# Causal attention with two heads in the two partition halves, scores and maximum blocks issued in pairs

## The edit

Heads are laid out two by two: the even head of a pair in partitions 0 to 52, the odd one in 64 to 116, so a score matmul contracts 53 rows of one half and a maximum block 52. The operands of both buffers lie in the shared region (before, the second buffer lay over `xTh` and `xTl`), each load from HBM is split into two transfers, and three fills with constants become two. In the unit, two scores are issued one behind the other, then two maximum blocks: in the first 8 steps one pair of wide blocks a step, in the last 4 two pairs of narrow blocks a step. In a pair, the two blocks' first 512 columns come first, then their remaining columns, then the two masks. Blocks are taken in another order (`block_of`), with `place_of` for the column of the result.

```diff
-        qop = [by_chunk(att_part("qop", [P, QC * QH * 512], F16)), by_chunk(xTh[:].rearrange("p k c -> p (k c)"))]
-        kop = [by_chunk(att_part("kop", [P, QC * QH * 512], F16)), by_chunk(xTl[:].rearrange("p k c -> p (k c)"))]
+        qop = [by_chunk(att_part(f"qop{i}", [P, QC * QH // 2 * 512], F16)) for i in range(2)]
+        kop = [by_chunk(att_part(f"kop{i}", [P, QC * QH // 2 * 512], F16)) for i in range(2)]
...
-            sp.dma_start(op[par][0:KR, q, :, :], src[:, par * QH:(par + 1) * QH, :]).then_inc(done, 16)
+            for w in range(2):
+                heads = src[:, par * QH:(par + 1) * QH, :].rearrange("r (j w) n -> r w j n", w=2)
+                sp.dma_start(op[par][KP * w:KP * w + KR, q, :, :], heads[:, w, :, :]).then_inc(done, 16)
...
+        def half_of(j, n):
+            return slice(KP * (j % 2), KP * (j % 2) + n)
+
+        def pe_max_part(pe, u, par, v, q):
+
+            j, qt = block_of(v)
+            w = min(512, (qt + 1) * P - q * 512)
+            if q == 0:
+                pe.wait_ge(mx_done, MU * u + v + 1)
+            nc.tensor.matmul(mid[:, 2 * (v % 2) + q, 0:w],
+                             qop[par][half_of(j, KR), qt // GT, j // 2, (qt % GT) * P:(qt % GT + 1) * P],
+                             kop[par][half_of(j, KR), q, j // 2, 0:w], start=True, stop=False, skip_group_check=True)
+
+        def pe_max_mask(pe, v):
+            qt = block_of(v)[1]
+            nc.tensor.matmul(mid[:, 2 * (v % 2) + qt // 4, (qt % 4) * P:(qt % 4 + 1) * P], ident[:], masks[:, 0, :],
+                             start=False, stop=True, skip_group_check=True).then_inc(s_ready, 1)
...
+            rows_ = half_of(j, KR + 1)
             last = nc.tensor.matmul(bank[e % 2][:, c0:512],
-                                    kop[par][0:KM + 1, kt // GT, j, (kt % GT) * P:(kt % GT + 1) * P],
-                                    qop[par][0:KM + 1, qc, j, c0:512], start=True, stop=not diag,
+                                    kop[par][rows_, kt // GT, j // 2, (kt % GT) * P:(kt % GT + 1) * P],
+                                    qop[par][rows_, qc, j // 2, c0:512], start=True, stop=not diag,
                                     skip_group_check=True)
...
-                for j in range(QH):
-                    pe_scores(pe, u, par, s, j)
-                    for v in M_SLOTS.get(QH * s + j, ()) if nxt else ():
...
-                        pe_max_block(pe, u + 1, 1 - par, v)
+                for i in range(0, QH, 2):
+                    pe_scores(pe, u, par, s, i)
+                    pe_scores(pe, u, par, s, i + 1)
+                    if nxt:
+                        e = QH * s + i
...
+                        if e < 2 * HEAVY and e % 4 == 0:
+                            for q in range(2):
+                                for v in (e // 2, e // 2 + 1):
+                                    pe_max_part(pe, u + 1, 1 - par, v, q)
+                            for v in (e // 2, e // 2 + 1):
+                                pe_max_mask(pe, v)
+                        elif e >= 2 * HEAVY:
+                            for v in (e - HEAVY, e - HEAVY + 1):
+                                pe_max_part(pe, u + 1, 1 - par, v, 0)
+                            for v in (e - HEAVY, e - HEAVY + 1):
+                                pe_max_mask(pe, v)
```

More of the change, by code:

```diff
@@ L56 @@
 KR = 4 + 3 * DH
-KM = 96
+KP = P // 2
 QC = T // 512
@@ L235, in by_chunk @@
         def by_chunk(v):
-            return v.rearrange("p (q j c) -> p q j c", q=QC, j=QH)
-        qop = [by_chunk(att_part("qop", [P, QC * QH * 512], F16)), by_chunk(xTh[:].rearrange("p k c -> p (k c)"))]
-        kop = [by_chunk(att_part("kop", [P, QC * QH * 512], F16)), by_chunk(xTl[:].rearrange("p k c -> p (k c)"))]
+            return v.rearrange("p (q j c) -> p q j c", q=QC, j=QH // 2)
+        qop = [by_chunk(att_part(f"qop{i}", [P, QC * QH // 2 * 512], F16)) for i in range(2)]
+        kop = [by_chunk(att_part(f"kop{i}", [P, QC * QH // 2 * 512], F16)) for i in range(2)]
         vals = att_part("vals", [P, B * 2 * TT * HH * VW], F32)
@@ L1165, in block_kernel @@
         HEAVY = MU // QC
[L1166 to L1170, removed]
+        M_OUT = 2 * QH + HEAVY
         HALF = 4 * QC
@@ L1188, in pe_qkv_blocks @@
                 if v == 0:
-                    pe.wait_ge(op_in[0], 48)
+                    pe.wait_ge(op_in[0], 96)
                 if v == HEAVY:
-                    pe.wait_ge(ql_in[0], 16)
+                    pe.wait_ge(ql_in[0], 32)
                 pe_max_block(pe, 0, 0, v)
@@ L1291, in sp_load_lower @@
             sp_load(sp, i, par, 0, 0, ql_in[par])
+        ORDER = (0, 1, 2, 3)
         def block_of(v):
-            return v % HEAVY // GT, GT * (QC - 1 - v // HEAVY) + v % GT
-        def pe_max_block(pe, u, par, v):
[L1299 to L1308, removed]
+            if v < HEAVY:
+                w, i = 1 - v % 2, v // 2
+            else:
+                w, i = 1 - v % 2, (v - HEAVY) // 2
+            return 2 * (i // GT) + w, GT * (QC - 1 - v // HEAVY) + i % GT
@@ new lines, in place_of @@
+        def place_of(v):
+            j, qt = block_of(v)
+            return v // HEAVY * HEAVY + j % 2 * (HEAVY // 2) + j // 2 * GT + qt % GT
+        def half_of(j, n):
+            return slice(KP * (j % 2), KP * (j % 2) + n)
+        def pe_max_part(pe, u, par, v, q):
+            j, qt = block_of(v)
+            w = min(512, (qt + 1) * P - q * 512)
[4 more added lines that the diff above has]
+                             kop[par][half_of(j, KR), q, j // 2, 0:w], start=True, stop=False, skip_group_check=True)
@@ L1310, in dve_max_block @@
+        def pe_max_mask(pe, v):
+            qt = block_of(v)[1]
+            nc.tensor.matmul(mid[:, 2 * (v % 2) + qt // 4, (qt % 4) * P:(qt % 4 + 1) * P], ident[:], masks[:, 0, :],
+                             start=False, stop=True, skip_group_check=True).then_inc(s_ready, 1)
+        def pe_max_block(pe, u, par, v):
+            for q in range(block_of(v)[1] // GT + 1):
+                pe_max_part(pe, u, par, v, q)
+            pe_max_mask(pe, v)
         def dve_max_block(dve, u, v):
-            qt = block_of(v)[1]
+            qt, at = block_of(v)[1], place_of(v)
@@ L1312, in dve_max_block @@
             dve.wait_ge(s_ready, MU * u + v + 1)
             flat = mid[:, 2 * (v % 2):2 * (v % 2) + 2, :].rearrange("p a b -> p (a b)")
-            nc.vector.tensor_reduce(mxs[:, v:v + 1], flat[:, 0:(qt + 1) * P], AX.X, ALU.max).then_inc(mx_done, 1)
+            nc.vector.tensor_reduce(mxs[:, at:at + 1], flat[:, 0:(qt + 1) * P], AX.X, ALU.max).then_inc(mx_done, 1)
         def dve_max_end(dve, u, h):
@@ L1338, in sp_max_row, with pe_scores @@
             sp.wait_ge(mT_done, 2 * u + h + 1)
-            sp.dma_start(qop[par][KM:KM + 1, QC - 1 - h, :, :].rearrange("p j c -> p (j c)"),
-                         mT[:, par, h, :]).then_inc(m_in[par][h], 16)
-        def pe_scores(pe, u, par, s, j):
+            for w in range(2):
+                row = KP * w + KR
+                sp.dma_start(qop[par][row:row + 1, QC - 1 - h, :, :].rearrange("p j c -> p (j c)"),
+                             mT[w * (HEAVY // 2):(w + 1) * (HEAVY // 2), par, h, :]).then_inc(m_in[par][h], 16)
+        def pe_scores(pe, u, par, s, i):
             qc, kt = STEPS[s]
             c0 = span(s)
-            e = QH * s + j
+            e, j = QH * s + i, ORDER[i]
             pe.wait_ge(exp_done, QH * NS * u + e + 1)
             diag = kt >= 4 * qc
+            rows_ = half_of(j, KR + 1)
             last = nc.tensor.matmul(bank[e % 2][:, c0:512],
-                                    kop[par][0:KM + 1, kt // GT, j, (kt % GT) * P:(kt % GT + 1) * P],
-                                    qop[par][0:KM + 1, qc, j, c0:512], start=True, stop=not diag,
+                                    kop[par][rows_, kt // GT, j // 2, (kt % GT) * P:(kt % GT + 1) * P],
+                                    qop[par][rows_, qc, j // 2, c0:512], start=True, stop=not diag,
                                     skip_group_check=True)
@@ L1360, in act_exp @@
             act.wait_ge(pv_done, NS * u + s + 1)
-            for j in range(QH):
-                e = QH * s + j
+            for i, j in enumerate(ORDER):
+                e = QH * s + i
                 act.wait_ge(st_ready, QH * NS * u + e + 1)
@@ L1397, in dve_out, with pe_unit @@
                                     ALU.mult).then_inc(att_done, 1)
-        def pe_unit(pe, u, par, i, nxt=True, steps={}):
-            pe.wait_ge(m_in[par][0], 16 * (i + 1))
+        def pe_unit(pe, u, par, step, nxt=True, steps={}):
+            pe.wait_ge(m_in[par][0], 32 * (step + 1))
             for s in range(NS):
                 if s == HALF:
-                    pe.wait_ge(m_in[par][1], 16 * (i + 1))
-                for j in range(QH):
-                    pe_scores(pe, u, par, s, j)
-                    for v in M_SLOTS.get(QH * s + j, ()) if nxt else ():
[L1409 to L1412, removed]
```

(23 more changed lines are left out.)

## What the kernel has to compute

```python
def _L1_attn_ref(x, Wq, bq, Wk, bk, Wv, bv, Wo, bo):
    E, H, D = 256, 16, 16
    ...
    q = proj(Wq, bq); k = proj(Wk, bk); v = proj(Wv, bv)     # (B, H, S, D)
    scores = jnp.einsum('bhqd,bhkd->bhqk', q, k) / math.sqrt(D)
    scores = jnp.where(causal[None, None], -jnp.inf, scores)
    scores = scores + _alibi_bias(S)[None]
    probs = jax.nn.softmax(scores, axis=-1)
    out = jnp.einsum('bhqk,bhkd->bhqd', probs, v)
    out = out.transpose(0, 2, 1, 3).reshape(B, S, E)
    return out @ Wo.T + bo
```

## Where the time went without the edit

| | us |
|---|---|
| median of three runs | 1084.91 |
| profiled execution / its span | 1084.34 / 1082.3 |
| TensorE, VectorE, ScalarE busy in the span | 894.5, 691.2, 519.0 |
| score matmuls of attention, first to last start | 554.4 to 844.9 |
| 594.60 to 630.60, about one unit: TensorE, VectorE, ScalarE busy | 33.46, 25.25, 23.86 of 36.00 |
| all 384 exponentials; all 256 maximum reductions | 173.0; 188.5 |

### Its profile

How to read it: one execution, slowest core, us unless ns; L and a number is a source line. 1 busy time by engine, 2 the same in 40 slices (tenths; PEclk the granted TensorE clock), 3 DMA queues, 4 the chain that set the end, 5 groups by cost and what they waited for, 6 DMA issues and landing times.

```text
span 1082.3 us, 20070 instructions
## 1 busy us (share of the span) xinstructions
PE 894.5 (83%) x6656; PEld 522.9 (48%) x6656; DVE 691.2 (64%) x1573; ACT 519.0 (48%) x987; POOL 182.9 (17%) x173
## 2 busy tenths in 40 slices
PE   3976454997888999868769999999988678899996
PEld 1654232554556776444324334443433445577753
DVE  5577979555764444885757777777762758544456
ACT  5772213454434554225136766666665435255431
POOL 1011101003540002632010000000000036200074
PEclk8998666798999999979889999999999779899998
DMA  8425910000122442314221101100100012233343
GB/s 297 137 82 235 404 40 0 1 2 33 57 73 74 128 126 78 91 39 138 87 73 27 24 17 32 32 16 16 32 2 1 1 40 74 79 122 122 100 118 122
DMA packets 55914, 85.78 MB, mean 79 GB/s; under 512 B 7704, under 2 KB 44696, under 8 KB 55832
## 3 DMA queue, kind: packets, MB, share of 16 engines
q1 hardware_dynamic: 47296, 65.87, 18.8%
q0 software_dynamic: 6144, 16.79, 5.0%
q10 hardware_dynamic: 2400, 2.14, 0.6%
HBM read 39.88 MB, written 45.35 MB: 79 GB/s over the span
## 4 chain that ended last, share of the span: by engine, by line
PE 45%; issue 28%; DVE 11%; ACT 5%; POOL 5%; DMA 4%; SPq 1%; POOLq 0%; DVEq 0%; ACTq 0%
PE mid L599 7%; PE bank L1349 7%; PE ybank L1372 6%; PE mid L1305 5%; PE ybank L621 5%; PE mid L545 4%; ACT shared L1364 3%; POOL shared L1137 3%; PE bank L589 3%; PE ybank L562 2%; PE mid L610 2%; DVE x L1015 2%; POOL scratch_tokens L1129 1%; DMA shared<-scratch_operands 1%; DMA xTl<-scratch_operands 1%
## 5 line engine op out<-in xcount | busy, mean ns | idle before, releaser
L1314 DVE TENSOR_REDUCE mxs<-mid 128x1 f32<-128x768 f32 (+7 forms) x256 | 188.5, 756 | 73.1 <-PE mid L1307 69.2
L1364 ACT ACTIVATE shared<-bank 128x512 f32<-128x512 f32 (+3 forms) x384 | 173.0, 489 | 93.4 <-PE bank L1354 62.5
L1137 POOL DMA_INDIRECT shared<-scratch_outputs,shared x64 | 64.1, 1002 | 220.2 <-issue 122.9
L562 PE MATMUL ybank<-wh,shared 128*128 128x256 f16 (+1 forms) x384 | 72.2, 276 | 20.3 <-DVE shared L975 14.3
L1027 DVE SCALAR_TENSOR_TENSOR shared<-mid,shared 128x176 f32<-128x176 f32 x78 | 26.7, 342 | 93.7 <-ACT shared L767 93.7
L599 PE MATMUL mid<-wh,shared 128*128 x312 | 85.5, 322 | 0.0
L1120 POOL TENSOR_TENSOR rstd<-ve,mhalf 128x4 f32<-128x4 f32 x24 | 31.7, 1319 | 294.6 <-DVE ve L812 294.5
L1372 PE MATMUL ybank<-shared,hT 128*17 128x512 f32 (+3 forms) x768 | 79.3, 491 | 0.0
L750 ACT ACTIVATE shared<-mid 128x512 f32<-128x512 f32 (+1 forms) x48 | 28.5, 595 | 101.8 <-PE mid L545 101.8
L1129 POOL DMA_INDIRECT scratch_tokens<-stage,shared x64 | 65.2, 1018 | 52.1 <-DVE shared L904 34.6
L763 ACT COPY shared<-bank 128x512 f16<-128x512 f16 x78 | 45.6, 585 | 58.0 <-PE bank L589 57.8
(11 more groups left out here) (262 smaller groups left out, 2016.1 us busy)
## 6 DMA issues: line engine op xcount, KB each, us to landing
scratch_tokens<-stage SPq DMA_DIRECT2D x34, 512.0 KB, 5.2
stage<-in_w SPq DMA_DIRECT2D x20, 532.0 KB, 3.7
hT<-scratch_tokens SPq DMA_DIRECT2D x78, 128.0 KB, 2.1
scratch_outputs<-hT SPq DMA_DIRECT2D x78, 128.0 KB, 2.0
scratch_operands<-shared SPq DMA_DIRECT2D x48, 128.0 KB, 1.8
shared<-scratch_operands SPq DMA_DIRECT2D x16, 208.0 KB
x<-in_x ACTq DMA_DIRECT2D x4, 512.0 KB, 12.1
out_x<-x SPq DMA_DIRECT2D x4, 512.0 KB, 3.3
```

The source lines that it names most:

```text
L562: last = nc.tensor.matmul(ybank[:, t // 2, (t % 2) * D:(t % 2 + 1) * D], us[r_, q % 3, t * P:(t + 1) * P], ws[r_, O_SP + c * D:O_SP + (c + ...
L1137: nc.gpsimd.indirect_dma_start(got[:, g % 2, t, j, :], None, y_dram, bass.IndirectOffsetOnAxis(ap=gidx[:, j, g * GT + t:g * GT + t + 1], a ...
L1314: nc.vector.tensor_reduce(mxs[:, v:v + 1], flat[:, 0:(qt + 1) * P], AX.X, ALU.max).then_inc(mx_done, 1)
L1364: nc.scalar.activation(prob_t[:, s % 2, j, c0:512], bank[e % 2][:, c0:512], ACT.Exp, scale=1 / SS).then_inc(exp_done, 1)
```

## Expected

TensorE's program order was taken to bound attention; upper-half steps would fall from 3.09 to near 2.8 us, saving some 2.5 us a unit, about 18 us over 7 of 8 units: 1067 us, between 1049 and 1085.

## Measured

Run time went up by 7.1%.

The changed kernel takes 1162.03 us (median of 4 executions, 1153.70 to 1179.03), against 1083.07 us (1080.20 to 1084.96) for the kernel before in the same session: a ratio of 1.0706, with a 95% interval of 1.0632 to 1.0780. It is 7% slower, 79 us. The profiled execution of the changed kernel is its slowest, 1179.03 us, which the ratio leaves out, so its rows show the loss somewhat larger: its granted clock over the whole span was 0.837, that of the other three executions 0.854 to 0.862, and that of the kernel before 0.915.

A forecast was written before the change was run, and what follows sets the result against it.

The forecast's parts named there:

- forecast's rival: Attention: refill of paired maximum blocks stalls TensorE, scores behind starve ScalarE, lower busy share costs clock; about 1098 us, no chance given.
- TensorE set the pace: Attention, upper-half step: TensorE's program order gives 3.09 us; ScalarE needs 2.38, VectorE 2.36, and both wait for TensorE.
- the halves overlap: Matmuls in different partition halves should overlap: maximum blocks, a wide pair costing about one block; a pair's scores often not.
- a step of about 2.8 us instead of 3.09: Upper-half steps: TensorE leaves the path, ScalarE's loop is near 2.8 us; about 0.3 us saved a step.
- counted as nothing: Narrow blocks' steps: the pairing's gap eats what the overlap gives, so no gain or loss was counted.
- minus 2.5: One attention unit: 8 steps save some 2.5 us; over 7 of 8 units about 18 us.
- The sum for VectorE: Upper-half step, VectorE's loop: two reductions and a new gap, together near 2.7 us.
- the gap: VectorE's wait in an upper-half step because both blocks of a pair are refilled together, about 0.5 us.

## Review

### Why the prediction was wrong

The forecast was 1067 us, 16 to 18 us faster. The kernel became 79 us slower, 1162.03 us against 1083.07.

**The main cause is TensorE's clock.** Laying two heads into the two halves cut a score matmul from 97 rows of the array to 53 and a maximum block from 96 to 52. With that cut alone, without pairs or overlap, the old kernel took 1341.0 us, and its granted clock in attention fell from 1.00 to about 0.50; with 65 and 64 rows it took 1226.9 us at 0.71 over five units. The rows cut were zeros on one side. The changed kernel, whose pairs overlap and so use both halves for part of the time, has 0.71 over a unit, 26 us of every 48 at 1.2 GHz, and takes 47.9 us a unit instead of 35.1. That overlap helps and does not hurt is shown by the same half-row matmuls taken out of one half in turn: 1322.0 us, clock 0.55.

**The step of the forecast that failed** is that it took the 1.00 of the attention stretch as given and charged the change for columns only. The forecast's rival named the clock, but with the wrong reading, that a lower busy share would cost it, and at some 13 us with the slower steps included. TensorE's busy share rose, from 32.96 of 35.10 us to 46.41 of 47.90, while the clock fell; at 53 rows it was busy for 70.00 of 70.00 us and had half the clock. The Trainium skill, "TensorE: Matmul & The Clock Gate", Part 1 on the clock gate, says that activity releases the throttle; the busy share of the profile does not show that activity here, and the measurement decides.

**Right: TensorE set the pace, and the halves overlap.** Two scores of 512 columns took the 0.39 us of one. The Trainium skill, "TensorE: Matmul & The Clock Gate", Part 3 on packing small matmuls, says that matmuls with tile positions of their own run concurrently in the same array; the trace agrees.

**Right for the unmasked steps only: a step of about 2.8 us instead of 3.09.** The forecast saved 0.3 us in each of the eight upper-half steps. At the upper clock an unmasked step of the changed kernel took 2.86 us. Its four steps on the diagonal, where a mask matmul follows each score, took 12.87 us at the upper clock instead of 11.17. A whole unit at clock 1.00 is seen only in a version with 64 rows a half, by added zeros, and with the masks behind both scores of a pair: its four unmasked steps gained 0.9 us together (10.35 against 11.27), the four masked ones lost 0.65 (11.82 against 11.17), and the four narrow ones, counted as nothing, lost 2.6 (13.61 against 11.00). Its unit took 37.5 us: plus 2.4 us where minus 2.5 was forecast. So with the clock held this version still lost, and the changed kernel, with its slower masked steps, would have too; by an estimate from these numbers, 3.5 us or more of the 12.8 that its unit lost are not the clock's. The sum for VectorE was also too small by its own row: 2.36 us for two reductions and 0.5 for the gap make 2.86, not 2.7.

**What the forecast left out of that sum.** First, the changes between half-row and full-row matmuls, about 0.1 us each way: 0.32 us from a score to its mask instead of 0.22, 0.16 us from the mask to the next score instead of 0.06. The Trainium skill, "TensorEngine Tiling (Array Packing)", section Key Properties, says that changing the tiling mode drains TensorE; these rows agree. With nothing paired, and only the maximum blocks small enough for a half (64 rows), a unit at clock 1.00 took 39.0 us instead of 35.1; that the changes did this is argued from their price and was not tested apart. Second, the order: on the old operands it took 1098.0 us, 15.4 us more. Of that, 7.0 us lie in six units at clock 1.00, and 6.1 us of these came with the scores in pairs alone (1091.2 us, ratio 1.0074); most of the rest lies in the first and the last unit, where the clock was lower than before. That this is the 1098 us of the forecast's rival is luck: the rival had TensorE stalled by the refill of a pair of blocks, and pairing the blocks added 0.9 us in those six units.

**What stays open.** Why the clock falls is shown only as far as these runs go. In the cuts of rows, changes between half-row and full-row matmuls came in together with fewer rows. For the rows speaks that 64 instead of 53 rows a half, with as many changes, raised the clock of a unit from 0.71 to 0.88 (1144.2 us), in one execution, and that empty full-row matmuls ahead of the scores raised it to 0.96 (1161.3 us). Against rows alone speaks that with 65 rows the same kernel had 1.00 in two units and 0.54 to 0.66 in three, and that full-row matmuls added at the end of each unit did not hold the clock in all of them. How the 2.4 us a unit at full clock divide between the order and the changes was not separated further: the order alone took 36.2 us a unit, and putting the widest blocks first changed nothing (1121.0 us). No version with halves came near the old kernel; the best took 1115.2 us.

### What to carry to other kernels

Before cutting the rows of a TensorE-bound stretch, look at its granted clock: padding rows of zeros can be part of what keeps it up (1083 us with 97 rows, 1341 with 53, same work). Judge such a change by the granted clock of the stretch and not by the busy share, which here rose while the clock fell. And count how often half-row and full-row matmuls follow each other in program order: two scores at once saved about 0.2 us here, and each change took about 0.1 back.

### What the runs showed of the hardware that was not expected

- With fewer rows in the matmuls and the same columns the granted clock in attention fell: 1.00 with 97, between 0.54 and 1.00 by unit with 65, about 0.50 with 53. TensorE was busy for 32.96 of 35.10, 59.00 of 60.00 (a window at 0.67) and 70.00 of 70.00 us. Rows whose products are zero made a difference.
- Two edits of the changed kernel brought the clock back: 0.71 a unit in the changed kernel, 0.88 in a unit with 64 rows a half or with the masks behind both scores of a pair, and 1.00 in three whole units with both.
- Empty full-row matmuls raised the clock (0.96 around one unit with 16 of them) without making the kernel faster (1161.3 us).
- A matmul that fits into half the rows, between matmuls that do not, costs about 0.1 us at each change at the upper clock; one of 65 rows costs nothing (0.23 us from score to mask). In a kernel with no pairs, in which only the maximum blocks were that small, a unit at full clock was 3.9 us longer.
